# Local attention: keys and queries projected with heads in the partitions, their rotation by swapping transfers

## The diff under test

Keys and queries of an image's 256 tokens are projected at once, with the weights as the stationary operand, so that features come out in the partitions and no transposes are needed. One tile carries the keys of the next image (T=0), the other its queries (T=1), in two halves h. ScalarE adds the bias as it takes the projection out of the accumulator (two activations for each half). Transfers copy even rows to odd rows and back (`swapped`); VectorE multiplies by the cosines, GpSimd multiplies the swapped copy by the sines and adds. Keys and queries are stored once for each image. The normalisation of later tokens moves on ScalarE from T=1, ahead of the exponentials, to T=0, behind them; the transposes of normalised tokens stand ahead of the scores instead of behind them.

```diff
 # SyncE
+            def swapped(s):
+                for h in range(2):
+                    sp.wait_ge(raw_r.sem, raw_r.upto(s, h + 1))
+                    sp.wait_ge(rot_r.sem, rot_r.upto(s - 1, h + 1))
+                    for e in range(2):
+                        sp.dma_start(sw[e::2, h], raw[1 - e::2, h]).then_inc(sw_in[h].sem, 16)
...
 # GpSimd
-            def rope_sums(t):
...
+            def rotated(s, i, part):
+                for h in range(2):
+                    pool.wait_ge(sw_in[h].sem, sw_in[h].upto(s))
+                    pool.tensor_tensor(sw[:, h], sw[:, h], rope_s[:, None, :].to_broadcast([P, 2, TOK]), ALU.mult
+                                       ).then_inc(s_rp, 1)
+                    pool.wait_ge(s_rp, s * 2 + (h + 1))
+                    pool.wait_ge(r1_r.sem, r1_r.upto(s, h + 1))
...
+                    out = (kT[:, i % 2], qT[:])[part]
+                    pool.tensor_tensor(out[:, 2 * h:2 * h + 2], r1[:, h], sw[:, h], ALU.add).then_inc(rot_r.sem, 1)
...
                 for T in range(2):
                     pool.wait_ge(s_p.sem, s_p.upto(i * 2 + T))
                     rounded(i, (range(2), range(2, 3))[T], ls)
...
-                    rope_sums(i * 2 + T + 1)
+                    rotated(i * 2 + T + 2, i + 1, T)
 # ScalarE
+            def biased(s, part, h):
+                act.wait_ge(pj_p.sem, pj_p.upto(s, h + 1))
...
+                for c in range(2):
+                    m = (1 - part) * KC + 2 * h + c
+                    ins = act.activation(raw[:, h, c], ps[:, 4 + h, c * TOK:(c + 1) * TOK], ACT.Identity,
+                                         bias=bias_cols[:, m:m + 1])
...
-                    act.wait_ge(kT_p.sem, kT_p.upto(t))
-                    act.wait_ge(qk_out[T].sem, qk_out[T].done(i, 1))
-                    act.activation(kT[:, T].rearrange("p c t -> p (c t)"), ps[:, 5], ACT.Copy).then_inc(kT_r.sem, 1)
+                    act.wait_ge(rot_r.sem, rot_r.upto(i * 2))
                     act.wait_ge(s_p.sem, s_p.done(t, 1))
                     # kbd: two scaled copies, now from kT instead of the accumulator
...
-                    act.wait_ge(qT_p.sem, qT_p.upto(t))
-                    act.activation(qT[:, T].rearrange("p c t -> p (c t)"), ps[:, 4], ACT.Copy).then_inc(qT_r.sem, 1)
                     if more:
                         values(t + 1, i + T, 1 - T)
-                    if more:
...
-                        key_bias()
...
-                        query_bias()
+                    if not last:
+                        turned(t + 3, (i + 1 + T) % 2, 1 - T)
                     att.scalar_exp(act, t, ps[:, 7])
                     if more:
                         paired_values(t + 1, 1 - T)
-                    if not last:
-                        turned(t + 2, T)
-                    if T == 1 and not last:
-                        act.wait_ge(st_r.sem, st_r.upto(i + 2))
-                        for U in range(2):
-                            normalised(i * 2 + 4 + U, U)
                     for g in range(2):
                         act.wait_ge(sub_r.sem, sub_r.upto(t, g + 1))
                         act.activation(p[:, g], p[:, g], ACT.Exp).then_inc(exp_r.sem, 1)
+                    if not last:
+                        biased(t + 2, T, 0)
...
                     # groups 2 and 3: sixteen exponentials with their own bias
...
+                    if not last:
+                        biased(t + 2, T, 1)
+                    if T == 0 and not last:
+                        act.wait_ge(st_r.sem, st_r.upto(i + 2))
+                        for U in range(2):
+                            normalised(i * 2 + 4 + U, U)
                     att.scalar_copy(act, t, ps[:, 7])
 # VectorE
-            def rope(t, T, part):
...
-                dve.tensor_tensor(r1[:, heads], x, rc[:, None, :].to_broadcast([P, H, DH]), ALU.mult)
-                for e in range(2):
-                    ins = dve.tensor_tensor(r2[:, heads, e::2], x[:, :, 1 - e::2],
-                                            rs[:, None, e::2].to_broadcast([P, H, DH // 2]), ALU.mult)
...
+            def cosines(s, h):
+                dve.wait_ge(raw_r.sem, raw_r.upto(s, h + 1))
+                dve.wait_ge(rot_r.sem, rot_r.upto(s - 1, h + 1))
+                dve.tensor_tensor(r1[:, h], raw[:, h], rope_c[:, None, :].to_broadcast([P, 2, TOK]), ALU.mult
+                                  ).then_inc(r1_r.sem, 1)
...
-                    if T == 0:
-                        binades(i, ls)
-                    elif not last:
-                        statistics(i + 2, ls)
                     att.vector_max(dve, t, ps[:, 7])
+                    if T == 0 and not last:
+                        statistics(i + 2, ls)
...
                     att.vector_norm(dve, t, ls)
-                    if more:
-                        rope(t + 1, 1 - T, 1)
-                    if T == 1 and not last:
+                    if T == 0:
+                        binades(i, ls)
+                    elif not last:
                         exponents(i + 1, ls)
...
+                    if not last:
+                        cosines(t + 2, 0)
+                        cosines(t + 2, 1)
 # TensorE
+            def rows_of_heads(s, u, part):
+                for h in range(2):
+                    pe.wait_ge(raw_r.sem, raw_r.upto(s - 1, h + 1))
+                    for m in range(2):
+                        c0 = (1 - part) * D + (2 * h + m) * P
+                        for k in range(KC):
+                            ins = pe.matmul(ps[:, 4 + h, m * TOK:(m + 1) * TOK], w[:, k, c0:c0 + P], xT[:, u, k],
+                                            start=(k == 0), stop=(k == KC - 1))
+                    ins.then_inc(pj_p.sem, 1)
...
-                    # waits for ks_r and qs_r, eight transposes of qk
+                    if T == 0:
+                        pe.wait_ge(rot_r.sem, rot_r.upto(i * 2))
                     # scores of the pooling queries
+                    if more:
+                        values(t + 1, (i + T) % 2, 1 - T)
+                    if not last:
+                        pe.wait_ge(xT_r.sem, xT_r.upto(t + 2))
+                        turn(t + 3, 1 - T)
+                    if T == 0:
+                        pe.wait_ge(rot_r.sem, rot_r.upto(i * 2 + 1))
                     # masks, then the scores
...
                     if not last:
-                        turn(t + 2, T)
-                    if more:
-                        pe.wait_ge(bk_r.sem, bk_r.upto(t + 1))
-                        project(ps[:, 5], 1 - T, slice(D, 2 * D)).then_inc(k_p.sem, 1)
-                        pe.wait_ge(bq_r.sem, bq_r.upto(t + 1))
-                        project(ps[:, 4], 1 - T, slice(0, D)).then_inc(q_p.sem, 1)
+                        pe.wait_ge(xT_r.sem, xT_r.upto(i * 2 + 3))
+                        rows_of_heads(t + 2, (i + 1) % 2, T)
```

More of the change, by code:

```diff
@@ L47 @@
 NCONST = _o
+NFIRST = NCONST - 2 * TOK
 def shape_constants():
@@ L58, in shape_constants @@
     rs = np.stack([-sin, sin], axis=-1).reshape(TOK, DH)
-    c["rope_c"] = rc.reshape(2, P, DH).transpose(1, 0, 2).reshape(P, 2 * DH)
-    c["rope_s"] = rs.reshape(2, P, DH).transpose(1, 0, 2).reshape(P, 2 * DH)
+    c["rope_c"] = np.tile(rc.T, (P // DH, 1))
+    c["rope_s"] = np.tile(rs.T, (P // DH, 1))
     c["par"] = np.stack([(p // DH) % 2 == 0, (p // DH) % 2 == 1], 1)
@@ L671, in attention_local @@
         bias_rows = K.bias_rows
+        bias_cols = K.bias_cols
+        rope_c, rope_s = K.rope[:, 0], K.rope[:, 1]
         pq = sb("pq", [P, KC, M])
@@ L683, in attention_local @@
         xn = sb("xn", [P, 2, D])
[L684 to L687, removed]
+        xT = sb("xT", [P, 2, KC, TOK])
+        raw = sb("raw", [P, 2, 2, TOK])
+        sw = sb("sw", [P, 2, 2, TOK])
+        r1 = sb("r1", [P, 2, 2, TOK])
         tg = sb("tg", [P, H])
@@ L691, in attention_local @@
         vbd = sb("vbd", [P, 2, 2, 4, KC, 2, DH + 1])
-        qT = sb("qT", [P, 2, KC, P])
-        kT = sb("kT", [P, 2, KC, P])
+        qT = sb("qT", [P, KC, TOK])
+        kT = sb("kT", [P, 2, KC, TOK])
         kbd = sb("kbd", [P, KC, 2, 2, S])
@@ L713, in attention_local @@
             "stc", "xnc", "xtp", "xTc", "vga", "vgb", "vsc", "vc", "tgc"))
-        k_p, q_p, kr_r, qr_r, ks_r, qs_r = (count(n) for n in ("kp", "qp", "ropek", "ropeq", "ksum", "qsum"))
-        qT_p, qT_r, kT_p, kT_r, kbd_r, pv_p, o_r = (count(n) for n in (
-            "qTp", "qTc", "kTp", "kTc", "kbdc", "pvp", "oc"))
+        pj_p, raw_r, r1_r, rot_r = (count(n, 2) for n in ("pjp", "raw", "r1c", "rot"))
+        sw_in = [count(f"sw_in{h}", 32) for h in range(2)]
+        kbd_r, pv_p, o_r = (count(n) for n in ("kbdc", "pvp", "oc"))
         s_p = count("sp", 4)
@@ L722, in attention_local @@
         pt_a = count("pta", 4)
-        bk_r, bq_r, bv_r = (count(n) for n in ("bias_k", "bias_q", "bias_v"))
+        bv_r, gate_r = count("bias_v"), count("gate")
+        s_rp = sem("rp")
         s_bits = sem("bits")
```

(164 more changed lines are left out.)

88 lines of the change are left out of this document (40 added, 48 removed).

## What the kernel has to compute

```python
q, k, v = jnp.split(x @ w_qkv + b_qkv, 3, axis=-1)      # split into heads of 16
q = _rope(q, cos, sin); k = _rope(k, cos, sin)          # (xe*cos - xo*sin, xe*sin + xo*cos)
sc = einsum('bhnqd,bhnkd->bhnqk', qb, kb) * scale        # within blocks of 64 tokens
out_local = einsum('bhnqk,bhnkd->bhnqd', masked_softmax(sc, causal), vb)
pa = softmax(einsum('hmd,bhnsd->bhnms', pq, kb) * scale) # four pooling queries for each block
lm_h = einsum('bhnms,bhnsd->bhnmd', pa, vb)              # landmarks; later stages use q, k, v again
```

## The kernel as it stood

| | |
|---|---|
| time, median of 3 runs | 1601.83 us (1601.72 to 1602.25) |
| span of the profiled execution (a launch of its own, not among the three) | 1605.5 us |
| busy share of the span: TensorE, VectorE, ScalarE, GpSimd | 89%, 76%, 59%, 37% |
| busy in the 100 us from 400 to 500 (local attention) | 100, 76.7, 79.7, 51.3 us |
| granted TensorE clock in that stretch | 1.00 |
| DMA share in that stretch | 0.33 |

### Profiler output for the unedited kernel

How to read it: one execution, slowest core, us unless ns; L and a number is a source line. 1 busy time by engine, 2 the same in 40 slices (tenths; PEclk the granted TensorE clock), 3 DMA queues, 4 the chain that set the end, 5 groups by cost and what they waited for, 6 DMA issues and landing times. The chain is left out here.

```text
span 1605.5 us, 32631 instructions
## 1 busy us (share of the span) xinstructions
PE 1436.2 (89%) x12318; PEld 932.7 (58%) x12318; DVE 1226.7 (76%) x2367; ACT 950.9 (59%) x2331; POOL 586.3 (37%) x607
## 2 busy tenths in 40 slices
PE   2199689999999999999978888789999799999997
PEld 2078456677776666777655766566665344444442
DVE  8999367777777777777725166269998899999996
ACT  6589368888778888878723143278885332233331
POOL 1000045545544555544400000037777533333332
PEclk9599799999999999999977799899999999999999
DMA  3023623333233333333272064367774344544443
GB/s 89 5 67 93 180 85 100 109 98 97 97 108 112 122 98 98 97 98 99 87 224 86 1 201 168 96 191 214 230 216 130 84 100 106 99 98 106 100 99 84
DMA packets 235645, 183.44 MB, mean 114 GB/s; under 512 B 166112, under 2 KB 167520, under 8 KB 235488
## 3 DMA queue, kind: packets, MB, share of 16 engines
q1 hardware_dynamic: 235488, 181.36, 39.7%
HBM read 94.18 MB, written 59.87 MB: 96 GB/s over the span
## 5 line engine op out<-in xcount | busy, mean ns | idle before, releaser
L1165 PE MATMUL al_ps<-w,al_xT 128*128 128x512 f32 (+2 forms) x1024 | 350.9, 496 | 0.0
L1165 PEld LDWEIGHTS al_ps<-w,al_xT 128*128 128x128 f32 x1024 | 192.0, 192 | 126.9 <-issue 107.3
L2323 POOL TENSOR_TENSOR ff_zq<-ff_z,ff_back 128x1024 bf16<-128x1024 fp8e4 x64 | 122.6, 1916 | 210.8 <-DVE ff_z L2347 210.8
L2289 ACT ACTIVATE ff_sg<-af_ps 128x1024 f32<-128x1024 f32 x64 | 65.5, 1024 | 148.7 <-PE af_ps L2372 148.7
L858 POOL TENSOR_TENSOR al_qv<-al_qv,al_qe 128x512 f32<-128x512 f32 x48 | 63.1, 1315 | 219.5 <-PE al_ps L1228 219.5
L2372 PE MATMUL af_ps<-wuT,xqT 128*128 128x512 bf16 x512 | 123.0, 383 | 7.2 <-DVE ff_z L2339 5.2
L2393 PE MATMUL af_ps<-wdT,ff_zT 128*128 128x512 bf16 x512 | 122.9, 383 | 6.6 <-DMA ff_zT<-ff_zq 6.6
L2372 PE MATMUL af_ps<-wgT,xqT 128*128 128x512 bf16 x512 | 121.0, 379 | 1.8 <-ACT ff_sg L2289 1.8
L2143 PE MATMUL af_ps<-ag_w,ag_aT 128*128 128x512 f32 x256 | 112.6, 593 | 1.7 <-ACT af_ps L1979 1.7
L992 ACT ACTIVATE al_p<-al_ps,al_mx 128x64 f32<-128x64 f32 x512 | 107.8, 355 | 0.0
L843 POOL TENSOR_TENSOR al_qk<-al_r 128x512 f32<-128x512 f32 x64 | 82.3, 1287 | 69.1 <-DVE al_r L1040 68.8
(11 more groups left out here) (321 smaller groups left out, 3273.6 us busy)
## 6 DMA issues: line engine op xcount, KB each, us to landing
al_hx<-h_s SPq DMA_DIRECT2D x36, 256.0 KB, 2.7
o_s<-al_o SPq DMA_DIRECT2D x32, 272.0 KB, 2.2
h_s<-tk_w SPq DMA_DIRECT2D x16, 512.0 KB, 3.8
v_s<-al_v SPq DMA_DIRECT2D x32, 256.0 KB, 2.3
k_s<-al_kT SPq DMA_DIRECT2D x32, 256.0 KB, 2.5
q_s<-al_qT SPq DMA_DIRECT2D x32, 256.0 KB, 2.8
lt_k<-k_s SPq DMA_DIRECT2D x16, 512.0 KB, 5.2
lt_v<-v_s SPq DMA_DIRECT2D x16, 512.0 KB, 3.8
```

The source lines that it names most:

```text
L1165: ins = pe.matmul(out, xT[:, T, k], w[:, k, cols], start=False, stop=True, skip_group_check=True)
L2289: act.activation(sg[:, u], gate.rearrange("p b n -> p (b n)"), ACT.Silu).then_inc(sg_r.sem, 1)
L2323: pool.tensor_tensor(zq[:, u].rearrange("p (k s) -> p k s", s=QB), z8[:, u].rearrange("p (k s) -> p k s", s=QB), back[:, u, :, None].to_br ...
```

## Measured

The kernel now needs 5.7% more time.

The changed kernel took 1698.41 us in the median (1689.92 to 1718.2, four runs) against 1602.04 us before. The profiled execution is the slowest of the four, 1718.2 us at a mean granted clock of 0.898 where the others have 0.908 to 0.919, so the ratio is taken over the other three: 1.0572 times the time before, 95% interval 1.0523 to 1.0622, some 92 us more. The forecast was 1610 us.

What follows compares the result with a forecast made beforehand. TensorE was taken to bound the local attention, 18.85 us a tile. Its work 21 us less, stalls 23 more, start 5 more, last two tiles 4 less, late swaps 5 more: about 8 us more, 1610 us, range 1586 to 1638.

Steps and rivals of the forecast that it cites:

- TensorE loses 0.68 us of work a tile, eight transposes less and narrower matmuls: Local attention: transposes (0.93 us) go, narrower projection adds 0.25; TensorE alone about 18.2 us a tile, 21 less over 31.
- TensorE stalls about 1.5 us in even tiles and hardly in odd ones: Local attention: ScalarE's last probability copy comes at about 12.8 us in even tiles, 11.3 in odd; fifteen even tiles return 23.
- A wait costs its length: Local attention, unstated: TensorE's stalls were counted at about 1.5 us per even tile, with no term for the clock.
- The start takes 5 us more, the last two tiles 4 us less: Kernel start projects both halves and waits for transfers, 5 us more; last two tiles some 4 us shorter.
- Late swaps of the queries cost 5 us: Queries' swap and two GpSimd products should just land before the next scores; 5 us added for tiles where they don't.
- The other side, 1578 us, if the normalisations find ScalarE free and no tile stalls: Whole kernel: saved transposes and shorter end count in full, about 1578 us; chance of faster 0.33.

## Looking back

### Why the prediction was wrong

The forecast had the direction (slower) and the place (ScalarE holds up TensorE in even tiles), but 1610 us where 1698.41 were measured: it put the waits at less than half of what they are, and the clock that TensorE loses behind them at nothing.

**The main cause.** In even tiles the normalisations, moved between the exponentials and the copies, let TensorE wait 1.83 us ahead of the pooled sums, and TensorE's clock falls to half for some 10 us from that wait on. With the two normalisations moved behind the copies and nothing else changed, the kernel took 1630.57 us, 64 us less by the ratios to the kernel before (1.0172 instead of 1.0572); with the wait left and eight matmuls put into it whose result nobody reads, 1644.22 us, 50 us less (1.026). The first shortens the 1.83 us to 0.42 and takes away nearly all of the fall, the second takes away the fall alone. The Trainium skill, "TensorE: Matmul & The Clock Gate", Part 1, has it that the throttled state is the default and "activity releases the throttle"; the trace agrees: with TensorE at work the granted clock is 1.00, it falls to 0.50 in the wait, and it is 1.00 again some 10 us later.

The sum by pair of tiles in the traces: 37.7 us before; 1.7 us less work on TensorE; 4.0 us of waits; 4.4 us of clock; 44.35 us after. From the first scores to those of the last image, fifteen pairs of which one kept its clock, the profiled executions take 664.0 us instead of 565.6, 98 of the 111 us between them; the start adds 7.9 us and what is left behind those scores 4.7.

Step by step:

- *TensorE loses 0.68 us of work a tile, eight transposes less and narrower matmuls.* Right in kind, and better than said. An odd tile with its clock full takes 18.94 us, of which 0.93 us are waits (the stretch from the transposes of the probabilities to the value matmuls is 3.61 us long instead of 2.68), so 18.0 us of work against 18.85: 0.8 us saved. The new projection itself takes 7.01 us from start to start.
- *TensorE stalls about 1.5 us in even tiles and hardly in odd ones.* This step failed in size: 3.0 and 0.9 us, some 36 us more over fifteen pairs. The sum took the last copy of the transposed probabilities as the end of ScalarE's part, with 0.6 us of matmuls behind it. What TensorE waits for is the copy of the pooled probabilities, ahead of those copies, and behind it stand the pooled sums and all value matmuls, 3.2 us. (The last copies end 13.6 us behind the scores in even tiles and 11.5 in odd ones, where 12.8 and 11.3 were put.) The maximum also starts 0.7 us later in even tiles than in odd ones, because the token statistics run on VectorE ahead of it; the bias evictions take 1.43 us, where 1.3 were put.
- *A wait costs its length.* This was in the forecast without being said: no term stood for the clock, and rows of a kernel without gaps (clock 1.00) were used for one with gaps. It is the largest miss and the main step that failed: 4.4 us in each pair whose clock fell, fourteen of fifteen in the profiled execution, and some 50 us in the times.
- *The start takes 5 us more, the last two tiles 4 us less.* Missed both ways: the first scores come 7.9 us later, and the last two tiles take 38.5 us instead of 34.3. Neither of the two has a projection for a later image to fill the softmax, so TensorE waits 4.1 us for VectorE in each where before it did so in the last alone, and they too run partly at half clock.
- *Late swaps of the queries cost 5 us.* They cost nothing: no row of TensorE in the steady part waits for the rotation. GpSimd waits up to 4.1 us for a transfer, and has the time (25.2 us busy in a pair of 44.35).
- *The other side, 1578 us, if the normalisations find ScalarE free and no tile stalls.* With them moved behind the copies the kernel still took 1630.57 us. The waits on the exponentials and the second bias eviction stay (1.6 us in an even tile, 0.9 in an odd one), and a pair takes 38.57 us, more than the 37.7 before. So the change did not pay even without its largest loss. Moving that eviction later as well gave 1679.59 us.

Set against the terms of the forecast the misses are, in us: the clock 50, the waits 36, the last two tiles 8, the start 3, TensorE's own work -5, the late swaps -5. That is 87, and 1698.41 is 88 above 1610.

That a wait on ScalarE alone brings the clock down was seen in the old kernel too: with its normalisations late and run twice it took 1649.42 us, TensorE waited 1.5 us a pair, and in twelve of fifteen pairs the clock fell for a shorter stretch that cost 1.5 us. What decides how long the clock stays down is open.

### What to carry to other kernels

Suppose one engine is busy without a gap, and a change takes work off it but puts another engine's work ahead of a result that it waits for. Such a change is to be counted at the first of those results, with all the work that stands behind it. A wait of TensorE has two prices, its length and what the clock loses behind it; look at the granted clock in stretches of some microseconds before and after a gap. Work that is not urgent (here the normalisation of later tokens) belongs behind the copies that others wait for, once it is clear what waits for it in turn: the second bias eviction, moved late as well, held up GpSimd and through it VectorE, and the kernel took 1679.59 us instead of 1630.57.

### What the runs showed of the hardware

- A wait of 1.83 us, with 0.53 us of another just ahead of it, was followed by about 10 us at half clock in fourteen of fifteen tiles, and by none in the fifteenth with the same waits. A wait of 1.5 us in the old kernel cost 1.9 us where the clock held (three pairs of fifteen) and 3.4 us where it fell.
- Small operations of VectorE on SBUF wait for GpSimd: four on two elements took 1 us each while it ran, and the next ones 0.16 us once it was done. The product of two 128x32 tiles behind the value matmuls is the plainest case, by the groups of the trace from 300 to 700 (line, engine, operation, tensors, shapes and count, then busy us and mean ns, then idle time ahead), before and after the change:

```profile
L1127 DVE TENSOR_TENSOR al_rg<-al_rden,al_omg 128x32 f32<-128x32 f32 x21 | 6.4, 305 | 0.7
```

```profile
L1166 DVE TENSOR_TENSOR al_rg<-al_rden,al_omg 128x32 f32<-128x32 f32 x18 | 19.9, 1105 | 0.6
```

  With the rotation now on GpSimd at that time, 305 ns became 1105. In an even tile of the changed kernel the product starts at 401.53 and takes 1.25 us, while GpSimd's addition runs from 401.46 for 1.27 us; with the second bias eviction moved late, a product takes 0.19 us at 429.32 while GpSimd stands still. The multiplication by the cosines, formerly from the accumulator (690 ns), takes 909 ns from SBUF. The Trainium skill, "SBUF — State Buffer", section "SBUF: two separate sides", says that GpSimd and VectorE share one pair of ports under an exclusive lock, which a VectorE operation with two SBUF inputs needs too when the GpSimd operation reads SBUF, so that the later one waits; these rows agree.
